# Attention stacks loaded to every fourth partition, with one key block for two heads

**Profiler page.** The page is one execution under the profiler, slowest core; times in us unless marked ns, Lnnn a source line. Parts: engine busy times, 40 slices in busy tenths (PEclk is TensorE's granted clock), DMA queues, the critical chain, the costliest instruction groups (busy, mean ns, idle before and its releaser), DMA issues.

```text
span 670.6 us, 13357 instructions
## 1 busy us (share of the span) xinstructions
PE 463.7 (69%) x3577; PEld 423.2 (63%) x3577; DVE 456.6 (68%) x1262; ACT 383.2 (57%) x1159; POOL 353.0 (53%) x338
## 2 busy tenths in 40 slices
PE   2377956768879798762299897899899789861000
PEld 1276846657768686641299897798889788850000
DVE  5345654848887878667378777687778777751877
ACT  2265754748778687641278776677678677730000
POOL 6320000007766446377777787877777777773000
PEclk9867877979898998885599999989899999995555
DMA  8999999999787879263699897888888788834996
GB/s 278 233 325 264 308 337 245 390 247 240 216 218 207 169 215 165 97 240 130 223 313 294 273 289 247 259 273 275 266 277 294 251 268 282 273 116 184 387 351 235
DMA packets 74560, 170.23 MB, mean 254 GB/s; under 512 B 12841, under 2 KB 38876, under 8 KB 72480
## 3 DMA queue, kind: packets, MB, share of 16 engines
q1 hardware_dynamic: 57072, 129.97, 65.7%
q0 software_dynamic: 17456, 39.89, 17.8%
HBM read 89.00 MB, written 86.17 MB: 261 GB/s over the span
## 4 chain that ended last, share of the span: by engine, by line
DMA 30%; issue 10%; DVE 9%; PE 7%; POOL 5%; ACT 2%; POOLq 1%; SPq 0%; DVEq 0%; ACTq 0%
DMA pairs<-osb,tok 23%; POOL pairs L431 4%; DMA rows<-pairs 3%; DMA xall<-pairs 2%; PE bank L661 2%; ACT pr L779 2%; POOL routed L422 1%; PE bank L511 1%; DVE osb L1157 1%; DVE xlo L1122 1%; DVE nm L989 1%; PE bank L671 1%; DMA routed<-rows,slots 1%; DVE wlo L1127 1%; PE bank L555 1%
## 5 line engine op out<-in xcount | busy, mean ns | idle before, releaser
L431 POOL DMA_INDIRECT pairs<-osb,tok x192 | 205.8, 1072 | 58.5 <-issue 55.8
L422 POOL DMA_INDIRECT routed<-rows,slots x128 | 125.5, 981 | 182.7 <-DMA routed<-pad_rows 113.4
L779 ACT ACTIVATE pr<-bank,nm 128x256 f32<-128x256 f32 (+1 forms) x256 | 103.9, 417 | 84.6 <-DVE nm L989 83.0
L989 DVE TENSOR_REDUCE nm<-bank 128x2 f32<-128x512 f32 x64 | 44.1, 690 | 70.5 <-PE bank L530 69.7
L661 PE MATMUL bank<-xhi,whi 128*128 128x336 f32 x256 | 88.2, 344 | 0.0
L661 PE MATMUL bank<-xhi,wlo 128*128 128x336 f32 x256 | 82.6, 323 | 0.0
L661 PE MATMUL bank<-xlo,whi 128*128 128x336 f32 x256 | 82.5, 322 | 0.0
L671 PE MATMUL bank<-cst,xt 112*128 112x112 f32 x384 | 51.3, 272 | 45.0 <-DVE xlo L1122 25.0
L671 PEld LDWEIGHTS bank<-cst,xt 112*128 112x128 f32 x384 | 41.2, 147 | 51.8 <-DVE xlo L1122 26.6
L856 ACT CAST hhi<-hT 128x336 fp32r<-128x336 f32 x64 | 30.3, 473 | 62.6 <-DVE hT L1141 60.0
L1122 DVE TENSOR_TENSOR xlo<-bank,xhi 128x336 fp32r<-128x336 f32 x128 | 58.6, 498 | 10.4 <-ACT xhi L833 10.3
(11 more groups left out here) (168 smaller groups left out, 1239.8 us busy)
## 6 DMA issues: line engine op xcount, KB each, us to landing
routed<-pad_rows SPq DMA_DIRECT2D x64, 462.0 KB, 11.4
xt<-routed SPq DMA_DIRECT2D x64, 462.0 KB, 4.6
wexp<-experts_dram SPq DMA_DIRECT2D x65, 384.0 KB, 3.6
xall<-pairs SPq DMA_DIRECT2D x8, 1024.0 KB, 7.0
rows<-pairs SPq DMA_DIRECT2D x8, 1024.0 KB, 7.2
q_stack<-parts SPq DMA_DIRECT2D x48, 128.0 KB
k_stack<-parts SPq DMA_DIRECT2D x48, 128.0 KB
parts<-q_parts SPq DMA_DIRECT2D x8, 512.0 KB, 4.7
```

Of the source, the lines that this page charges most:

```text
L422: pool.indirect_dma_start(out=routed, out_offset=bass.IndirectOffsetOnAxis(ap=slots[:, t, k:k + 1], axis=0), in_=rows[:, t, :], in_offset= ...
L431: pool.indirect_dma_start(out=pairs, out_offset=bass.IndirectOffsetOnAxis(ap=tok[k][0:PT, j:j + 1], axis=0), in_=osb[k][0:PT, j, :], in_of ...
L779: last = act.activation(dst[s % 2][:, h, :], src[:, h * n:(h + 1) * n], ACT.Exp, bias=nm[:, s % 2, maxima + h:maxima + h + 1], scale=1.0, ...
L989: dve.reduce_max(nm[:, s % 2, 0:2], ps_s1[s % 2][:, :].rearrange("p (h k) -> p h k", h=2), axis=AX.X, negate=True).then_inc(nm1_ready, 1)
```

**Old kernel.**

| | before |
|---|---|
| median of 3 runs | 669.64 us |
| the profiled execution's own time | 672.44 us |
| its span | 670.6 us |
| mean granted TensorE clock | 0.862 |
| PE / DVE / ACT / POOL busy | 463.7 / 456.6 / 383.2 / 353.0 us |
| DMA packets, moved | 74560, 170.23 MB, mean 254 GB/s |

**Computes.**

```python
x = x + attn(layernorm(x))          # q, k, v, scores / sqrt(16), causal mask, softmax, values, wo
h = layernorm(x)
probs = softmax(h @ gate_w.T); topk_w, topk_idx = top_k(probs, 8)
for e in range(64):                 # c = the token's weight for expert e, 0 if not chosen
    out += c[:, None] * ((silu(h @ w1[e].T) * (h @ w3[e].T)) @ w2[e].T)
x = x + out
```

**Change tried.** The loads of the stacks are laid out anew. Row g of feature d goes to partition 4d + g, where it went to 16g + d. In the query stack even heads use the lower 64 partitions and odd heads the upper 64, zeros elsewhere; the key stack holds the even head of a pair below and the odd head above, so that one key block serves both heads and the tile has half the size. The columns of `wq`, `wk` and their biases are permuted on the host, so that the four pairs of a half lie one after the other in DRAM: a piece that one descriptor moves grows from 1 KB to 4 KB. A half of a batch takes nine loads (six of 64 KB for queries, three of 128 KB for keys) where it took six of 128 KB. The bytes and the matmuls' shapes stay.

```diff
-            qs, ks = (esb(n, [P, NH, SEQ], fp32r) for n in ("q_stack", "k_stack"))
+            qs = esb("q_stack", [P, 2, PAIRS, SEQ], fp32r)
+            ks = esb("k_stack", [P, PAIRS, SEQ], fp32r)
...
-                heads = slice(half * HALF, (half + 1) * HALF)
-                for i, (dst, vs) in enumerate(((qs, (0, 1, 0)), (ks, (0, 0, 1)))):
-                    held( qk_out[i], b * 16 + 16)
...
-                    for g, v in enumerate(vs):
-                        sp.dma_start(dst[g * HD:(g + 1) * HD, heads, :].bitcast(fp32),
-                                     parts[i, v, heads].rearrange("h d t -> d h t")).then_inc(stacks_in[half], 16)
+                cols = slice(half * HALF, (half + 1) * HALF)
+                held( qk_out[0], b * 16 + 16)
...
+                for g, v in enumerate((0, 1, 0)):
+                    for r in range(2):
+                        sp.dma_start(qs[r * P // 2 + g:(r + 1) * P // 2:ROW_STEP, r, cols, :].bitcast(fp32),
+                                     parts[0, v, half, r * P // 2:(r + 1) * P // 2, :]
+                                     .rearrange("(d s) t -> d s t", s=HALF)).then_inc(stacks_in[half], 16)
+                held( qk_out[1], b * 16 + 16)
...
+                for g, v in enumerate((0, 0, 1)):
+                    sp.dma_start(ks[g:P:ROW_STEP, cols, :].bitcast(fp32),
+                                 parts[1, v, half].rearrange("(d s) t -> d s t", s=HALF)).then_inc(stacks_in[half], 16)
...
-                    pe.matmul(late[:, h * SEQ:(h + 1) * SEQ], qs[:, 2 * s + h, P:SEQ], ks[:, 2 * s + h, :],
+                    pe.matmul(late[:, h * SEQ:(h + 1) * SEQ], qs[:, h, s, P:SEQ], ks[:, s, :],
                               start=(h == 0), stop=False)
...
-                    pe.matmul(ps_s0[:, h * P:(h + 1) * P], qs[:, 2 * s + h, 0:P], ks[:, 2 * s + h, 0:P],
+                    pe.matmul(ps_s0[:, h * P:(h + 1) * P], qs[:, h, s, 0:P], ks[:, s, 0:P],
                               start=(h == 0), stop=False)
...
+    order = np.arange(D).reshape(DC, PAIRS // 2, 2, HD).transpose(0, 2, 3, 1).reshape(-1)
```

More of the change, by code:

```diff
@@ L33 @@
 MAX_OVER = 115
-STACK = 3 * HD
-STACK_DMAS = 16 * 6
-HALF = NH // 2
+TURNS = 3
+ROW_STEP = 4
+STACK_DMAS = 16 * 3 * TURNS
+HALF = PAIRS // 2
 FILLS = (6, 14, 6, 14, 6, 12, 6)
@@ L52, in program @@
     pairs = nc.dram_tensor("pairs", [T * TOPK, D], fp32, kind="Internal").ap()
-    parts = nc.dram_tensor("parts", [2, 2, NH, HD, SEQ], fp32, kind="Internal").ap()
+    parts = nc.dram_tensor("parts", [2, 2, DC, P, SEQ], fp32, kind="Internal").ap()
     over_table = nc.dram_tensor("over_table", [P, 4], i32, kind="Internal").ap()
@@ L293, in parts_out @@
                     held( qkl_ready[i], b + 1)
-                    sp.dma_start(parts[i].rearrange("v (c h) d t -> (h d) v c t", c=DC),
+                    sp.dma_start(parts[i].rearrange("v c p t -> p v c t"),
                                  qkp[i][:, :, :].bitcast(fp32).rearrange("p v (c t) -> p v c t", c=DC)).then_inc(qk_out[i], 16)
@@ L299, in stacks @@
                 held( s0_done, unit(b - 1, (half + 1) * PAIRS // 2))
-                heads = slice(half * HALF, (half + 1) * HALF)
-                for i, (dst, vs) in enumerate(((qs, (0, 1, 0)), (ks, (0, 0, 1)))):
-                    held( qk_out[i], b * 16 + 16)
-                    if isinstance(b, int) and b == 0:
-                        sp.wait_ge(s_empty, i + 1)
-                    for g, v in enumerate(vs):
-                        sp.dma_start(dst[g * HD:(g + 1) * HD, heads, :].bitcast(fp32),
-                                     parts[i, v, heads].rearrange("h d t -> d h t")).then_inc(stacks_in[half], 16)
+                cols = slice(half * HALF, (half + 1) * HALF)
+                held( qk_out[0], b * 16 + 16)
+                if isinstance(b, int) and b == 0:
+                    sp.wait_ge(s_empty, 1)
+                for g, v in enumerate((0, 1, 0)):
[4 more added lines that the diff above has]
+                held( qk_out[1], b * 16 + 16)
+                if isinstance(b, int) and b == 0:
+                    sp.wait_ge(s_empty, 2)
+                for g, v in enumerate((0, 0, 1)):
+                    sp.dma_start(ks[g:P:ROW_STEP, cols, :].bitcast(fp32),
+                                 parts[1, v, half].rearrange("(d s) t -> d s t", s=HALF)).then_inc(stacks_in[half], 16)
             firsts, peeled = [sum(FILLS[:i]) for i in range(len(FILLS))], len(FILLS) // 2
@@ L399, in _ @@
         def _(pool):
-            for stack in (qs, ks):
-                pool.memset(stack[:, :, :].bitcast(fp32).rearrange("p h t -> p (h t)"), 0.0).then_inc(s_empty, 1)
+            pool.memset(qs[:, :, :, :].bitcast(fp32).rearrange("p r s t -> p (r s t)"), 0.0).then_inc(s_empty, 1)
+            pool.memset(ks[:, :, :].bitcast(fp32).rearrange("p s t -> p (s t)"), 0.0).then_inc(s_empty, 1)
             for i, (part, whole) in enumerate(zip(split, raw)):
@@ L1210 @@
     experts = np.concatenate([w13t, np.transpose(w2, (0, 2, 1))], axis=2)
-    bq, bk = a["L0_attn_bq"].reshape(DC, P), a["L0_attn_bk"].reshape(DC, P)
+    order = np.arange(D).reshape(DC, PAIRS // 2, 2, HD).transpose(0, 2, 3, 1).reshape(-1)
+    bq, bk = a["L0_attn_bq"][order].reshape(DC, P), a["L0_attn_bk"][order].reshape(DC, P)
     p = np.arange(P)
@@ L1223 @@
         "x": a["L0_attn_x"].reshape(T, D),
-        "wq": a["L0_attn_wq"].T, "wk": a["L0_attn_wk"].T, "wv": a["L0_attn_wv"].T, "wo": a["L0_attn_wo"].T,
+        "wq": a["L0_attn_wq"][order].T, "wk": a["L0_attn_wk"][order].T, "wv": a["L0_attn_wv"].T, "wo": a["L0_attn_wo"].T,
         "bqk": np.stack([*bq, *bk], axis=1), "bv": np.stack([*a["L0_attn_bv"].reshape(DC, P)], axis=1), "bo": a["L0_attn_bo"][None, :],
```

**Outcome.** New time over old: 1.0137, so slower.

| | before | with the change |
|---|---|---|
| median | 671.48 us (4 runs, 669.06 to 675.34) | 681.64 us (4 runs, 678.01 to 682.99) |
| the profiled execution's span | 670.6 us | 680.0 us |
| mean granted TensorE clock | 0.862 | 0.860 |
| DMA packets, mean rate | 74560, 254 GB/s | 66112, 250 GB/s |

The ratio is 1.0137, with a 95% interval of 1.007 to 1.0205: the change makes the kernel slower by 1.4%, some 10 us.

What follows compares the result with a forecast made beforehand. The prediction took the DMA queue to bound attention's first four batches: seven halves at 3.2 us make 22 us, less 2 us held by engine work, so 20 us saved and 649.5 us, range 638 to 660.

Steps and rivals of the forecast that it cites:

- What bounds the kernel: Attention's first four batches: the DMA queue is the limit; TensorE waits 34.5 us for stacks, GpSimd 113.4 us for the last fill.
- A half saves 2.7 to 4.7 us: Stack loads: a half takes some 6.6 us, the new load 1.9 to 3.9 us; 3.2 us taken as saved.
- The fills end earlier: Routing buffer fills behind the stack loads: they end earlier, so GpSimd's scatters and the expert loop start sooner by the same amount.
- The way to a slower end that I named: Stack loads: each pays a fixed cost without overlap, a half takes 9 us, adding 17 us, 687 us; slower by over 1% 0.04.

**Why the prediction was wrong.**

I forecast 649.5 us with a range of 638 to 660; the kernel took 681.64 us, against 671.48 before. The main cause is a price that the sum didn't have: the 64 fills of the routing buffer, whose code the change leaves alone, fell from 411 to about 322 GB/s. A fill that took 1.15 us takes 1.47 us. Fifty-two fills stand ahead of the loads that batch 3's first score waits for, in the same queue, so 52 x 0.32 = 16.6 us come onto that path; for all 58 fills behind a load, which GpSimd's scatters wait for, it is 18.5 us.

**What bounds the kernel: right.** Attention's first four batches do hang on the DMA queue, and what is lost there reaches the end. Batch 3's first score starts 12.1 us later (143.5 to 155.6 us), the last score 14.2 us later (286.2 to 300.4), GpSimd's first scatter 15.6 us later (150.6 to 166.1 us), the first expert's first matmul 14.0 us later (328.2 to 342.2 us), and the span ends 9.4 us later. Some 3 us of the lag come back in the expert loop and some 2 us in the final sum; why was not traced.

**"A half saves 2.7 to 4.7 us": the mis-sized term.** I put a half of the new loads between 1.9 us, at the rate of the fills, and 3.9 us, for nine issues, and took 3.2 us as saved. The 0.43 us for an issue came from the old loads, but an issue of the new form takes 0.59 us. Nine take 5.6 us with their gaps, about as long as the old transfer ran, 6.6 us by my sum (which goes with 120 GB/s; at 110 GB/s it is 7.1 us). The engines show it, with a share of 0.35 and 98 GB/s while a half is loaded. From first issue to first score a half of batch 3 went from 8.6 to 7.4 us: 1.1 us gained and not 3.2; in batches 1 and 2 the first half gained 0.6. Over the seven halves ahead of batch 3's first score that makes an estimated 4 to 8 us and not 22. With six loads in place of nine, over half the partitions, batch 3 starts 13.9 us earlier than with the change and the kernel takes 670.94 us: this bounds the loads by their issues.

**"The fills end earlier": the step that failed.** The prediction had GpSimd's scatters start earlier by as much as the loads save. It let the fills keep 414 GB/s, as if that were a property of the fills. It was one of their place. Before, most of them were issued before the old loads ahead of them, which moved at 110 to 126 GB/s, had landed, and then ran behind them without a gap. Take that away from the kernel before, by a wait for the loads ahead of each group of fills, and its fills run at 323 GB/s and it takes 697.41 us. Give it to the changed kernel, by dummy loads of the old form ahead of the fills, and they run at 411 GB/s (the kernel takes 695.61 us, since it pays for the dummy loads). So the new layout isn't needed for slow fills and doesn't keep them from running fast: what counts is what runs ahead of them.

**What stays open** is how the slow loads do it. It isn't the number of issues: fills of two experts each run at 345 GB/s and the kernel at 684.52 us. It isn't work ahead as such: behind a fast store of 1.9 or 2 MB the fills run at 339 and 345 GB/s. Two accounts are left. Either the pieces of a transfer must be prepared before the engines reach them, and this goes slowly while the engines move at full rate (a group of 14 took 20.7 and 22.3 us to issue in those two runs, against 11.1 to 14.8 us where slow loads ran ahead); or the slow loads leave the 16 engines in an order in which their pieces don't meet. The run with two experts to a fill speaks against the first: a group was fully issued by 93.7 us, and what was left of it moved at 323 to 351 GB/s over the next 8 us, while in the kernel before the fills left after the last issue moved at 411. But no run shows that the pieces of a transfer are ready when its issue ends, and none tested the second account.

The old loads, to 16 neighbouring partitions each, moved at 110 to 126 GB/s. The Trainium skill, page "SBUF — State Buffer", section "Door 1: The DMA port swizzle", says that the rate of a DMA depends on how many of SBUF's 16 ports its partitions reach, four neighbouring partitions sharing one. By it 16 neighbouring partitions reach four ports, and an estimate from the page's 435 GB/s for all 16 is 109 GB/s; the trace agrees, at the lower end of its rates.

Fills of 924 KB in place of 462 KB, stores on SyncE's queue, moved at 345 GB/s against 315 to 329 and brought no time. The Trainium skill, page "DMA: Bandwidth & Descriptors", section "Measured (HBM→SBUF, 128 partitions, SWDGE, issued from GpSimd)", advises transfers of 1 MiB and more, by loads that GpSimd issued; a change of size toward it wasn't what these fills lacked.

**The way to a slower end that I named**, a fixed cost of each load that doesn't overlap, with 9 us for a half and 687 us, isn't what happened: a half became a little shorter.

**What to carry to other kernels.**

A transfer can be too fast for the queue that issues it. Before splitting or spreading loads, multiply their number by the time that one issue of that very form takes, and compare it with the transfer that it is to replace. A slow transfer can also be what lets the work behind it in the queue run well: when it goes, look at the rate of its neighbours, by stretches, before counting the gain. Here fewer and wider loads (six of 128 KB) gave the loads' gain, but only as much as the fills took back: the kernel took 670.94 us, the time that it took before.

**What the runs showed of the hardware that was not expected.**

- The same fills, from the same 112 partitions to the same addresses, run at 411 GB/s behind loads that move at 110 to 141 GB/s, and at 315 to 345 GB/s behind the new loads, an empty queue or a fast store, with the engines' busy share at 0.98 to 1.03 in both.
- The queue itself was slowed: an issue of a fill took 0.32 us at the median before and 0.96 us with the change; a group of 14 took 11.1 to 13.0 us before, 18.0 to 19.3 us after.
- An issue of a load to every fourth partition took 0.59 us, whether it moved 64 KB or 128 KB, in 16 pieces or in 32, against 0.43 us for 128 pieces of 1 KB to neighbouring partitions.
